# Attention in four blocks of mixed TensorE work per pair of heads instead of eight steps

### Which function is being tuned?

```python
Q = _conv(x, Wq, 1)            # 1x1: 4096 queries of each image
K = _conv(x, Wk, 2)            # 2x2, stride 2: 1024 keys
V = _conv(x, Wv, 2)
attn = softmax(einsum('bhnd,bhmd->bhnm', Qh, Kh) * DK ** -0.5 + bias)
out = einsum('bhnm,bhmd->bhnd', attn, Vh)        # back to (b, c, h, w)
p = _conv(out, Wproj, 1)
p = (p - mean(p)) * rsqrt(var(p) + EPS) * bn_gamma + bn_beta    # over b, h, w
y = x + p
return layernorm_over_channels(y) * ln_gamma + ln_beta
```

### What was edited?

A pair is now four blocks. Block b makes the scores of units 2b and 2b + 1 in one go. The projection of a tile is one run of twelve matmuls in block 0. The product with the values is in three parts of 3, 3 and 2 key tiles, in blocks 1 to 3. Other units are turned by TensorE (1, 3 and 7 instead of 2, 5 and 7), and five of the six turned halves go through bank g_ps, the projection's, with one left in vt_ps. There are four buffers for the split halves instead of two; the constant table inv_fac is a column instead of 64 copies of it. The orders of ScalarE, VectorE, GpSimd and the queue of the turns follow the four blocks. The computation is the same. The diff, cut (the waits on semaphores are renumbered accordingly):

```diff
     HM = MT // 2
-    MOVED = {0: 0, 1: 1, 3: 2, 4: 3, 6: 4}
-    NM = len(MOVED)
-    POOLED = {0: 0, 3: 1, 6: 2}
-    TURNED = {2: 0, 7: 0, 5: 1}
+    MOVED = {0: 0, 2: 1, 4: 2, 5: 3, 6: 4}
+    NM, HB = len(MOVED), 4
+    POOLED = {0: 0, 4: 1, 5: 2}
+    TURNED = {1: 0, 3: 1, 7: 2}
+    PARTS = ((0, 3), (3, 6), (6, 8))
     assert PU == 2 * NT and CT == 4 and (CHUNKS - 2) % GROUP == 0 and GROUP == SLOTS
...
-        half_hi = sb("half_hi", [P, 2, NR], F16)
-        half_lo = sb("half_lo", [P, 2, NR], F16)
+        half_hi = sb("half_hi", [P, HB, NR], F16)
+        half_lo = sb("half_lo", [P, HB, NR], F16)
...
-        def moved_at(c, p, k):
-
-            n = NM * p + MOVED[k]
-            return n % 2, NM * CP // 2 * c + n // 2
+        def moved_at(c, p, k, back=0):
+
+            n = NM * p + MOVED[k] - back
+            return n % HB, NM * CP // HB * c + n // HB
...
         def probs_at(p, k):
-            return t_probs[:, TURNED[k]] if k in TURNED else probs[:, (NM * p + MOVED[k]) % 2]
+            return t_probs[:, (3 * p + TURNED[k]) % 2] if k in TURNED else probs[:, (NM * p + MOVED[k]) % 2]
...
-                def scores(c, p, k, phase):
-                    unit = PU * (CP * c + p) + k
...
+                def scores(c, p, b, phase):
+
+                    for k in (2 * b, 2 * b + 1):
+                        unit = PU * (CP * c + p) + k
...
+                            wait(pe, exp_done, unit - SLOTS + 1)
+                        for n in range(3):
...
-                    turn(p, (5, 7, 7)[n], (0, 0, 1)[n], v_ps).then_inc(v_turned, 1)
+                def turn_v(pair, p):
+
+                    pe.wait_ge(exp_done, PU * pair + 8)
+                    wait(pe, o_done, pair)
+                    turn(p, 7, 0, v_ps).then_inc(v_turned, 1)
 
                 def turn_g(pair, p, n):
...
+
+                    k, half = ((1, 0), (1, 1), (3, 0), (3, 1), (7, 1))[n]
+                    pe.wait_ge(exp_done, PU * pair + k + 1)
+                    if n < 4:
+                        wait(pe, gt_lo_done, 5 * pair + n)
+                    turn(p, k, half, g_ps).then_inc(g_turned, 1)
...
-                        projects = there(cc * CT + mo, TILES)
+                        projects, multiplies = there(cc * CT + mo, TILES), there(pair - 1, PAIRS)
                         c1, p1 = pair_at(c, p, 1)
-                        for k in range(PU):
-                            if there(PU * pair + k, UNITS) or there(PU * pair + k - 1, UNITS):
-                                scores(c, p, k, phase)
-                            if k < 2 and projects:
-                                if k == 0:
-                                    if there(pair - 2, PAIRS):
-                                        pe.wait_ge(spread_done, pair - 1)
-                                    wait(pe, proj_done, cc * CT + mo)
-                                if k == 1 and there(pair - 1, PAIRS):
-                                    turn_v(pair - 1, p1, 0)
-                                o_proj(cc, mo, k)
-                            elif k == 1 and there(pair - 1, PAIRS):
-                                turn_v(pair - 1, p1, 0)
-                            if k in (2, 3) and there(pair - 1, PAIRS):
-                                turn_v(pair - 1, p1, k - 1)
-                            if k == 3 and there(pair - 1, PAIRS):
+                        for b in range(PU // 2):
+                            if there(PU * pair + 2 * b, UNITS) or there(PU * pair + 2 * b - 1, UNITS):
+                                scores(c, p, b, phase)
+                            if b == 0 and projects:
+                                if there(pair - 2, PAIRS):
+                                    pe.wait_ge(spread_done, pair - 1)
+                                o_proj(cc, mo)
+                            if b == 0 and multiplies:
+                                turn_v(pair - 1, p1)
+                            if b == 1 and multiplies:
                                 if projects:
                                     pe.wait_ge(proj_done, cc * CT + mo + 1)
                                 elif there(pair - 2, PAIRS):
                                     pe.wait_ge(spread_done, pair - 1)
                                 else:
-                                    pe.wait_ge(gt_lo_done, 3 * (pair - 1) + 2)
-                                turn_g(pair - 1, p1, 2)
-                            if k in (5, 6) and there(pair, PAIRS):
-                                wait(pe, gt_lo_done, 3 * pair + k - 5)
-                                turn_g(pair, p, k - 5)
-                            if k == 7 and there(pair - 1, PAIRS):
-                                pe.wait_ge(gt_lo_done, 3 * pair + (2 if there(pair, PAIRS) else 0))
+                                    pe.wait_ge(gt_lo_done, 5 * (pair - 1) + 4)
+                                turn_g(pair - 1, p1, 4)
+                            if b > 1 and there(pair, PAIRS):
+                                turn_g(pair, p, 2 * b - 3)
+                            if b and multiplies:
+                                pv(c1, p1, b - 1)
+                            if b in (1, 2) and there(pair, PAIRS):
+                                turn_g(pair, p, 2 * b - 2)
+                            if b == 3 and multiplies:
+                                pe.wait_ge(gt_lo_done, 5 * pair + (4 if there(pair, PAIRS) else 0))
                                 spread_inv(pair - 1)
-                            if k >= 4 and there(pair - 1, PAIRS):
-                                pv(c1, p1, k - 4)
 
...
                     if k in MOVED:
-                        buf, before = moved_at(c, p, k)
-                        wait(act, half_lo_done[buf], before)
-                    elif k == 2:
-                        wait(act, v_turned, 3 * pair)
-                    elif k == 5:
-                        wait(act, v_turned, 3 * pair - 2)
-                        wait(act, g_turned, 3 * pair)
+                        buf, before = moved_at(c, p, k, 2)
+                        if there(NM * CP * c + NM * p + MOVED[k] - 2, NM * PAIRS):
+                            act.wait_ge(half_lo_done[buf], before + 1)
+                    elif k == 1:
+                        wait(act, g_turned, 5 * pair - 1)
+                    elif k == 3:
+                        wait(act, v_turned, pair)
+                        wait(act, g_turned, 5 * pair)
                     else:
-                        act.wait_ge(g_turned, 3 * pair + 2)
+                        act.wait_ge(g_turned, 5 * pair + 2)
...
+                        here, multiplies = there(pair, PAIRS), there(pair - 1, PAIRS)
                         c1, p1 = pair_at(c, p, 1)
...
-                        for k in range(PU):
...
+                        if here:
+                            exps(c, p, 0, phase)
+                        if there(cc * CT + mo, TILES):
+                            n = cc * CT + mo
+                            act.wait_ge(proj_sum, n + 1)
+                            wait(act, stats_done, n)
+                            wait(act, proj_stored, 16 * n)
+                            nc.scalar.copy(proj[:, :], g_ps[:, :]).then_inc(proj_done, 1)
+                        if multiplies:
+                            turned_v(pair - 1, p1)
+                            turned_g(pair - 1, p1, 4)
+                        if here:
+                            exps(c, p, 1, phase)
+                            exps(c, p, 2, phase)
+                            turned_g(pair, p, 0)
+                            split(c, p, 2)
+                            turned_g(pair, p, 1)
+                            exps(c, p, 3, phase)
+                            exps(c, p, 4, phase)
+                            turned_g(pair, p, 2)
+                            turned_g(pair, p, 3)
+                            exps(c, p, 5, phase)
+                            exps(c, p, 6, phase)
+                        if multiplies:
+                            act.wait_ge(spread_sum, pair)
+                            wait(act, o_lo_done, pair - 1)
+                            nc.scalar.copy(o_sb[:, :], g_ps[:, :]).then_inc(spread_done, 1)
+                        if here:
+                            split(c, p, 6)
+                            exps(c, p, 7, phase)
 
...
-                            if there(unit, UNITS):
-                                dve.wait_ge(scores_ready, unit + 1)
...
+                        if here:
+                            highest(c, p, 0, phase)
+                        if multiplies:
+                            split(c1, p1, 6)
+                            turned_v(pair - 1, p1)
+                        if here:
+                            highest(c, p, 1, phase)
+                            highest(c, p, 2, phase)
+                        if multiplies:
+                            turned_g(pair - 1, p1, 4)
+                            dve.wait_ge(exp_done, PU * pair)
```

(186 more changed lines are left out.)

27 lines of the change are left out of this document (removed).

### What did one profiled run look like?

How to read it: one execution, slowest core, us unless ns; L and a number is a source line. 1 busy time by engine, 2 the same in 40 slices (tenths; PEclk the granted TensorE clock), 3 DMA queues, 4 the chain that set the end, 5 groups by cost and what they waited for, 6 DMA issues and landing times. The chain is left out here.

```text
span 4534.6 us, 76231 instructions
## 1 busy us (share of the span) xinstructions
PE 3952.2 (87%) x22680; PEld 2471.8 (55%) x22680; DVE 2841.3 (63%) x2974; ACT 2635.9 (58%) x4464; POOL 2218.1 (49%) x1714
## 2 busy tenths in 40 slices
PE   7999999899788888888888888888888888888787
PEld 6787877688444444445444444444544444445332
DVE  2102021544577777677777767777777777776699
ACT  2011010444577777677776767767766677776697
POOL 5544543000355555455555555555555555555453
PEclk9999999899899999999999989999999999999899
DMA  4222221777777777787777787777778777776897
GB/s 135 71 86 83 70 79 51 269 292 286 222 148 150 149 145 152 169 162 155 145 152 145 152 175 153 151 147 149 151 156 180 143 145 150 149 151 131 296 348 257
DMA packets 1556582, 736.64 MB, mean 162 GB/s; under 512 B 1366768, under 2 KB 1415920, under 8 KB 1554160
## 3 DMA queue, kind: packets, MB, share of 16 engines
q1 hardware_dynamic: 1504944, 706.99, 67.6%
q10 hardware_dynamic: 51264, 25.18, 1.9%
HBM read 237.02 MB, written 159.39 MB: 87 GB/s over the span
## 5 line engine op out<-in xcount | busy, mean ns | idle before, releaser
L994 DVE TENSOR_REDUCE neg_max<-s_ps 128x1 f32<-128x1024 f32 x1024 | 1246.3, 1218 | 428.9 <-ACT t_probs L918 152.3
L748 PE MATMUL s_ps<-k_sb,q_in 64*128 64x512 f32 x6144 | 1012.9, 435 | 44.2 <-ACT probs L918 24.7
L1027 POOL CAST half_hi<-probs 128x1024 f16<-128x1024 f32 x384 | 398.3, 1037 | 1254.3 <-ACT probs L918 1168.1
L1030 POOL TENSOR_TENSOR half_lo<-probs,half_hi 128x1024 f16<-128x1024 f32 x384 | 821.8, 2140 | 43.6 <-DMA pt_lo<-half_lo 14.5
L821 PE MATMUL vt_ps<-pt_hi,v_sb 128*64 128x512 f16 x4096 | 642.4, 394 | 174.7 <-DVE pt_lo L959 172.1
L748 PEld LDWEIGHTS s_ps<-k_sb,q_in 64*128 64x128 f32 x6144 | 513.8, 190 | 450.5 <-issue 344.9
L918 ACT ACTIVATE t_probs<-s_ps,neg_max 128x1024 f32<-128x1024 f32 x384 | 426.7, 1111 | 140.1 <-DVE neg_max L994 139.6
L918 ACT ACTIVATE probs<-s_ps,shift 128x1024 f32<-128x1024 f32 x384 | 428.5, 1116 | 27.7
L333 DVE TENSOR_TENSOR k_lo<-t_ps,k_hi 128x512 fp32r<-128x512 f32 x32 | 22.1, 692 | 627.7 <-ACT k_hi L284 627.7
L821 PEld LDWEIGHTS vt_ps<-pt_hi,v_sb 128*64 128x64 f16 x4096 | 192.9, 111 | 406.9 <-DVE pt_lo L959 207.1
L959 DVE SCALAR_TENSOR_TENSOR pt_lo<-vt_ps,pt_hi 128x512 f16<-128x512 f32 x384 | 263.5, 686 | 236.4 <-ACT pt_hi L880 236.4
(11 more groups left out here) (105 smaller groups left out, 7162.1 us busy)
## 6 DMA issues: line engine op xcount, KB each, us to landing
q_scr<-q_sb SPq DMA_DIRECT2D x128, 512.0 KB, 2.9
q_in<-q_scr SPq DMA_DIRECT2D x128, 512.0 KB, 3.6
x_in<-x SPq DMA_DIRECT2D x63, 1024.0 KB, 7.8
p_scr<-proj SPq DMA_DIRECT2D x128, 256.0 KB, 2.3
p_in<-p_scr SPq DMA_DIRECT2D x32, 1024.0 KB, 7.3
out<-o SPq DMA_DIRECT2D x32, 1024.0 KB, 5.2
xq_in<-x SPq DMA_DIRECT2D x31, 1024.0 KB, 5.5
k_sb<-k_scr SPq DMA_DIRECT2D x16, 1024.0 KB, 6.7
```

The lines of the kernel that those rows point to most:

```text
L748: return nc.tensor.matmul(slot(phase, p, k)[:, m * CH:(m + 1) * CH], q_in[own, p % 2, q_part, nt * P:(nt + 1) * P], k_sb[own, p, k_part, m ...
L994: nc.vector.tensor_reduce(neg_max[:, k % 4:k % 4 + 1], slot(phase, p, k)[:, :], AX.X, ALU.max, negate=True).then_inc(max_done, 1)
L1027: nc.gpsimd.tensor_copy(half_hi[:, buf, :], probs_at(p, k)).then_inc(half_hi_done[buf], 1)
L1030: nc.gpsimd.tensor_tensor(half_lo[:, buf, :], probs_at(p, k), half_hi[:, buf, :], ALU.subtract).then_inc(half_lo_done[buf], 1)
```

### How long did it take before?

| | |
|---|---|
| time of the kernel | 4530.93 us |
| time of the profiled execution | 4536.41 us, its span 4534.6 us |
| TensorE matmuls (PE) busy | 3952.2 us, 87% of the span |
| TensorE weight loads (PEld) busy | 2471.8 us, 55% |
| VectorE (DVE) busy | 2841.3 us, 63% |
| ScalarE (ACT) busy | 2635.9 us, 58% |
| GpSimd (POOL) busy | 2218.1 us, 49% |
| DMA queue that carries the turned probabilities | 706.99 MB, 67.6% of 16 engines' span |
| from 3000 to 3500 us: loads of q_in (one for each pair) | 21 |

### What happened to the run time?

Change in run time: +10.0%.

The changed kernel takes 4988.59 us (median of 4 runs, 4980.36 to 4996.06) against 4534.89 us for the kernel before in the same comparison: ratio 1.100, 95% interval 1.0976 to 1.1025. It is 10% slower, outside the predicted range and on the other side.

What follows compares the result with a forecast made beforehand. The prediction took TensorE to set the pace in attention. From 4531 us it took off 155 for fewer changes of kind and added 25 for new waits, about 4400; it predicted 4405 us, range 4310 to 4540.

Steps and rivals of the forecast that it cites:

- the changes of kind on TensorE cost time: TensorE in attention: four of eight score exits vanish, 1.0 us a pair; with 0.2 more elsewhere, about 155 us saved.
- I put the new waits at about 0.2 us a pair above the old, giving back 25 us.: TensorE in attention: waits on the shared bank, unit 7's low half and earlier exponentials add 25 us in all.
- the 2.3 us a pair that I took: TensorE's old waits in attention: 32.6 us on turned halves and 15.3 us on the g bank in 21 pairs.
- the four buffers take away the long stalls behind a turned half: Attention: four buffers for split halves would remove the long stalls behind a turned half; no size of its own.
- The named way to the other side: Attention's chain scores, maximum, exponential, turn, two-step eviction sets pace: 0.6 us more a pair, about 4610 us; slower chance 0.20.

### Why was the prediction wrong?

- **The main cause.** The regrouping put the product of probabilities and values 3.1 us earlier in the pair: TensorE comes to it 7.28 us after the pair's first scores instead of 10.39 us. The product needs the probabilities of all eight units. The last of them to be turned by the DMA queue is unit 6, and the transfer of its low f16 half (the low half of unit 6) leaves only at 6.42 us and lands at 11.7, so the product starts at 12.34 us. TensorE waits 5.06 us in the pair shown and 4.1 us a pair on average, 528 us in all, and in the pair shown it runs at a granted clock of 0.54 for 3.7 us behind the wait. With this one half not waited for, and everything else unchanged, transfers included, the kernel took 4303.5 us instead of 4988.6; with the product moved one block later it took 4498.9 us. The wait and the clock behind it explain the whole loss and hide a gain.
- **Right: the changes of kind on TensorE cost time.** I had them at about 155 us for 128 pairs, from 0.25 us for each exit from the scores. Where the wait was taken away TensorE was busy 2459.8 us in attention against 2583.7 before, 124 us less, and the score matmuls of the whole kernel 876.5 us against 1012.9. The Trainium skill, "TensorEngine Tiling (Array Packing)", section "Key Properties", says that a change of tiling mode drains TensorE; the rows agree with a cost at such places, 0.25 us behind the scores.
- **The step that failed: "I put the new waits at about 0.2 us a pair above the old, giving back 25 us."** TensorE's idle time in attention rose by 327 us, 2.6 us a pair, and its busy time, which should have fallen by 124 us, rose by 116. I had counted what the turned halves and the exponentials wait for. The waits for turned halves did not grow by 25 us; they fell, from 373.6 to 133 us. The wait that makes the loss, 528 us for a transfer, was at nothing in the sum: I had not put the arrival of each input of the product beside the new time at which the product starts. The rows for it were in the trace of before. The low half of unit 6 was issued 7.28 us after the first scores and landed at 10.4, and the product started at 11.47: about 1 us of slack, where the start was to move by 3. (The old waits were also more than the 2.3 us a pair that I took: TensorE's idle time from 3000 to 3500 us is 67.4 us, 3.2 us for each of 21 pairs.)
- **Also missed: what goes ahead of this half.** The change put the 512 KB load of the next queries right ahead of it, where before the load left 1.22 us after the first scores. From issue to landing the half then took 4.5 us instead of 3.1 (medians from 3000 to 3500 us). With the load moved behind the half it took 3.1 us again, the product of the pair shown started 2.5 us earlier, and the kernel took 4684.9 us, 304 us less.
- **Right, but beside the point: that the four buffers take away the long stalls behind a turned half.** The product's waits for one fell from 172.1 to 23.2 us; how much of this is the buffers' doing no run separates. A buffer does not bring the last half sooner: with VectorE's split of unit 6 done 1.2 us earlier, the half still left at 6.57 us.
- **The named way to the other side had the wrong chain.** It was VectorE and ScalarE as the pace, at about 4610 us. Both were less busy by share than before (56% and 52% of the span), the kernel was slower than that by nearly 380 us, and with the same work on both and the transfer not waited for it took 4303.5 us.
- **The clock was missing from the sum.** It was 0.98 in attention before and I let it stand. It fell to 0.88. Against the kernel without the wait, 240 of 676 us are busy time at a lower clock: more than a third of what the wait costs is paid in this second way.

Not tried: the product in its later place together with the queries' load behind the half, and the product in its later place with other work between the two turned halves that then meet in one bank.

### What carries over to other kernels?

When an order of work is changed, write down for each consumer that moves earlier when its last input lands, measured from the same mark in both orders; a transfer issued by another engine does not move with it. An average DMA share of 0.79 hides bursts, and a load that nobody needs yet should not stand ahead of the one that TensorE needs next. If a wait can't be removed, put other work into it or break it up, since a long gap on TensorE is paid once as idle time and again as matmuls at half rate.

### What did the runs show of the hardware that I had not expected?

The same idle time cost more in fewer, longer pieces. The kernel before and the one with the product moved one block later (4498.9 us) have the same idle time in attention, 399 and 404 us. The first has it in some 370 waits for turned halves of 1.0 us each on average, at a clock of 0.98; the second mostly in 122 waits of 2.8 us, at 0.94. With VectorE's split of unit 6 moved earlier (4810.2 us), a pair waited 1.66 and 1.67 us in two places and the product's groups of four matmuls took 0.62 us, as at full clock; with one wait of 5.06 us, in the changed kernel, they took 1.06 us. The length of a wait alone does not decide, though. With the queries' load moved behind the half one wait of 2.56 us was followed by groups of 1.06 us, at a clock of 0.58; with the product one block later one wait of 2.73 us was followed by twelve score matmuls in 1.66 us, at a clock of 1.00. What decides between the two, the runs do not say.
